# Cross-attention and a mixture of experts on one core: table factors in bf16 pairs, earlier down quarters, two chunks added by DMA, the mask in eight matmuls

## The chip, the cores and the metric

The kernel runs on 1 core of one Trainium2 chip. The metric is the device time of one execution in microseconds (us), lower is better, as the median of several runs.

## The reference

Two layers, both with a residual, on x of 64 x 64 tokens of 128 features (4096 tokens). `_layernorm(x)` has no gain; the second one below has `ln_g` and `ln_b`.

```python
# cross attention: 16 heads of 8 features, 64 queries by 64 keys for each of 64 batches
q, k, v = heads(norm(x) @ Wq.T), heads(ctx @ Wk.T), heads(ctx @ Wv.T)
masked = where(mask, (q @ k.T) * SCALE, -1e9)
weights = softmax(masked) * mask; weights = weights / max(weights.sum(-1), 1e-9)
x = x + (weights @ v) @ Wo.T
# feed-forward: 7 routed experts, 2 for each token, and one shared
h = _layernorm(norm(x), ln_g, ln_b).reshape(Tn, D)
top_vals, top_idx = jax.lax.top_k(h @ Wr, TOP_K); gates = softmax(top_vals)
# place of a choice in its expert; places over CAPACITY (366) are dropped
pos = jnp.sum(jnp.cumsum(onehot, axis=0) * onehot, axis=-1) - 1
ye = (silu(xe @ W1) * (xe @ W3)) @ W2          # for each expert
routed = zeros.at[tok].add(out_slots * gates)
shared = silu(h @ W1s) * (h @ W3s) @ W2s
x = x + routed + shared
```

## The kernel before, in words

Everything is written out by hand for five instruction streams (TensorE, VectorE, ScalarE, GpSimd, and SyncE, which starts most DMAs), which wait for each other on semaphores. Each engine runs its own stream in the order of the code.

**Attention.** 32 tiles of 128 tokens go through a pipeline of 32 steps. In a step TensorE adds the mask's bias to the score banks (L673), adds the scores (L679), weighs the values (L702), transposes the probabilities (L687) and projects (L653 to L657, L711, L718). `score` puts the mask in with 16 bf16 matmuls on parts of 32 rows by 64 columns of the array, two halves of the mask for each of four head groups and two batches. VectorE takes the maximum (L1102) and subtracts it (L1108), ScalarE takes exponentials and copies, GpSimd spreads the keys (L506).

**Units and slots.** The feed-forward runs over 15 units: chunks 0 to 5 of 512 tokens through the shared expert, 7 experts of 366 slots, then chunks 6 and 7. A unit has four up quarters. A slot is `up(n, f)`, six matmuls (L799 to L801) in three products of high and low parts, and the down quarter of the unit before, `down(n - 1, f)` (L830). Slot 4n + f is quarter f of unit n. ScalarE takes silu (L996), VectorE multiplies (`gate_slot`, L1318), and `up` of a slot waits for the gate two slots before. The low part of a shared unit is made by GpSimd (`lower_unit`, L500), of an expert's by VectorE (L1175), after ScalarE has made the high part (L983).

**Routing.** During slots 9 to 22 VectorE ranks each token's two choices and makes a table that says which token sits in which of 21 blocks of 128 slots. For each of 64 tiles of choices, `at_lane` (one-hot over 128 lanes, L1286, eight `place_lanes` of eight tiles) is multiplied on TensorE by `carried` (L776, eight `fill_table`). `carried` is a one-hot over 21 blocks (`at_block`, L1269) times one of five values: tile number, row, and the gate in three bf16 parts. VectorE makes the first two planes (L1276), GpSimd splits the gates (L574 to L578) and makes the other three in eight parts (L582), around its `lower_unit(4)` and `lower_unit(5)`. `TABLE_SLOTS` says after which slot which part is filled. `read_table` (from L1300) reads the table once all eight are in.

**Experts.** GpSimd gathers three blocks of rows for each expert by indirect DMA (L610), four experts ahead; TensorE transposes them (L838); VectorE scales them (L1324) and, behind each expert, weighs its output with the gate (`gate_output`, L1393, the tile ye, two experts deep). GpSimd adds ye to the output rows in DRAM by indirect DMA (L628), three for each expert, and each expert's scatters wait for those before to land. Chunks below `FIRST_ADDED` (5) are added to x by GpSimd (`add_shared`, L569) and stored by SyncE; the others are stored without it, and at the end GpSimd issues a DMA for each that adds the shared output to them (L636). The last of these waits for VectorE's last copy (L1419). The down quarters of unit 5 stand between the up quarters of the first expert.

## Time and profile before

| what | value |
|---|---|
| median of 3 runs | 319.88 us (319.29 to 323.44) |
| the profiled execution's own time | 320.43 us |
| its span, first to last instruction | 318.6 us |
| mean granted TensorE clock | 0.958 |
| busy: TensorE, VectorE, GpSimd, ScalarE | 85%, 71%, 55%, 49% of the span |

Times in rows are us from the span's start. A timeline row has the start, the duration, the engine (PE is TensorE, DVE is VectorE, ACT is ScalarE, POOL is GpSimd), the line, the operation, output <- inputs and their shapes, the count, and in brackets the idle time of the engine before it with what ended it. An f32 matmul of 128 columns has two records. A row of a stretch has the stretch and its length, then busy time and instructions of TensorE's matmuls, its weight loads, VectorE, ScalarE and GpSimd, then the granted clock (1.00 is 2.4 GHz), the share of the DMA engines and GB/s. A row of a group has its line, form and count, then busy us and mean ns of one, then idle time ahead of it. `shared_room` holds at_lane, and later the gathered rows; `scores` and `turned_probs` are banks of PSUM.

### The profile page before, as it was taken

The numbers are of one execution on the slowest core, as the hardware profiler recorded it, in microseconds if no ns is written. First come the engines' busy times: TensorE is split into PE (matmuls) and PEld (weight loads), VectorE is DVE, ScalarE is ACT, GpSimd is POOL, SyncE is SP. The second block draws the span as 40 slices with busy tenths as digits, with TensorE's granted clock in tenths as the row PEclk, the third lists the DMA queues.
The fourth block names the chain that finished last, engine by engine and source line by source line (L and its number), as shares of the span: only waits on it lengthen the run. The fifth ranks groups of instructions, "written<-read, shape, count | busy, mean of one in ns | idle before, by whom it ended". The sixth has DMA issues, their size and how long they took to land.

```text
span 318.6 us, 11888 instructions
## 1 busy us (share of the span) xinstructions
PE 272.3 (85%) x4969; PEld 232.6 (73%) x4969; DVE 224.9 (71%) x478; ACT 157.6 (49%) x310; POOL 175.5 (55%) x331
## 2 busy tenths in 40 slices
PE   3598899999999989985999994789659999999990
PEld 2476677777887777764768883668549999999880
DVE  3958789899999878894756789398625667676420
ACT  3167776677777667866642371124113445443220
POOL 6444434454545454693651325974475787666662
PEclk9969999999999999999999999599958999999998
DMA  7911323333333330013232011011012223322238
GB/s 202 294 37 39 103 70 87 101 103 104 103 106 104 101 101 22 4 43 95 68 113 66 3 33 34 0 35 33 19 49 66 35 42 43 34 27 25 25 30 96
DMA packets 28405, 21.44 MB, mean 67 GB/s; under 512 B 2544, under 2 KB 25328, under 8 KB 28352
## 3 DMA queue, kind: packets, MB, share of 16 engines
q1 hardware_dynamic: 23072, 17.14, 18.6%
q0 software_dynamic: 5280, 3.54, 8.9%
q8 instruction: 40, 0.66, 0.8%
q14 instruction: 13, 0.11, 0.1%
HBM read 14.25 MB, written 6.42 MB: 65 GB/s over the span
## 4 chain that ended last, share of the span: by engine, by line
PE 51%; POOL 13%; DVE 11%; issue 11%; DMA 7%; ACT 3%; POOLq 0%; SPq 0%; DVEq 0%; ACTq 0%
PE turned_probs L687 10%; PE bank L702 7%; POOL out_rows L628 6%; PE scores L679 5%; DMA out_rows<-ye,to_row 5%; PE turned_probs L830 4%; PE scores L673 4%; PE bank L657 4%; PE scores L799 3%; PE scores L800 3%; PE scores L801 3%; POOL shared_room L610 3%; DVE shared_room L1286 2%; PE bank L653 2%; PE bank L718 2%
## 5 line engine op out<-in xcount | busy, mean ns | idle before, releaser
L996 ACT ACTIVATE silu<-scores 128x512 f32<-128x512 f32 (+1 forms) x60 | 32.3, 539 | 87.9 <-PE scores L801 87.9
L1318 DVE TENSOR_TENSOR gated<-silu,scores 128x512 f32<-128x512 f32 (+1 forms) x60 | 36.8, 614 | 43.9 <-ACT silu L996 43.8
L506 POOL TENSOR_TENSOR k_masked<-qk,slot_mask 128x512 f32<-128x512 f32 x32 | 33.3, 1041 | 54.3 <-issue 40.0
L799 PE MATMUL scores<-unit_parts,w_high 128*128 128x512 f32 (+1 forms) x120 | 49.5, 413 | 10.1 <-POOL unit_parts L500 6.5
L1102 DVE TENSOR_REDUCE row_max<-scores 128x16 f32<-128x1024 f32 x32 | 39.2, 1224 | 16.0 <-PE scores L679 15.2
L916 ACT ACTIVATE probs_t<-turned_probs 128x1024 f32<-128x1024 f32 x32 | 32.8, 1023 | 35.7 <-PE turned_probs L687 35.7
L830 PEld LDWEIGHTS turned_probs<-w_sb,gated 128*128 128x128 f32 x336 | 45.4, 198 | 2.3
L830 PE MATMUL turned_probs<-w_sb,gated 128*128 128x128 f32 x336 | 45.9, 281 | 0.0
L800 PE MATMUL scores<-unit_parts,w_high 128*128 128x512 f32 (+1 forms) x120 | 44.7, 373 | 0.0
L801 PE MATMUL scores<-unit_parts,w_low 128*128 128x512 f32 (+1 forms) x120 | 44.7, 372 | 0.0
L628 POOL DMA_INDIRECT out_rows<-ye,to_row x21 | 33.8, 1610 | 14.0 <-DMA out_rows<-ye,to_row 8.0
L1108 DVE TENSOR_TENSOR shared_room<-scores,row_max 128x1024 f32<-128x1024 f32 x32 | 39.2, 1224 | 1.1
L929 ACT ACTIVATE shared_room<-shared_room,exp_scale 128x1024 f32<-128x1024 f32 x32 | 36.5, 1142 | 5.0 <-DVE shared_room L1108 5.0
L687 PE MATMUL turned_probs<-ident,shared_room 128*128 128x128 f32 x256 | 36.0, 284 | 1.2 <-issue 1.2
L702 PEld LDWEIGHTS bank<-v_block,probs_t 128*32 128x32 f32 x2048 | 21.6, 110 | 17.7 <-issue 14.5
L799 PEld LDWEIGHTS scores<-unit_parts,w_high 128*128 128x128 f32 x120 | 23.7, 197 | 13.6 <-issue 11.3
L687 PEld LDWEIGHTS turned_probs<-ident,shared_room 128*128 128x128 f32 x256 | 28.2, 143 | 3.1 <-issue 1.4
L610 POOL DMA_INDIRECT shared_room<-normed,from_row x21 | 21.3, 1015 | 15.3 <-DVE from_row L1305 6.5
L702 PE MATMUL bank<-v_block,probs_t 128*32 128x18 f32 x2048 | 25.4, 187 | 4.2 <-DVE att L1127 2.4
L801 PEld LDWEIGHTS scores<-unit_parts,w_low 128*128 128x128 f32 x120 | 23.4, 195 | 2.8
L800 PEld LDWEIGHTS scores<-unit_parts,w_high 128*128 128x128 f32 x120 | 23.7, 197 | 1.5
L679 PE MATMUL scores<-k_masked,qk 32*64 32x256 f32 x512 | 23.4, 400 | 0.5 <-issue 0.4
(192 smaller groups left out, 486.8 us busy)
## 6 DMA issues: line engine op xcount, KB each, us to landing
w_sb<-in_w SPq DMA_DIRECT2D x21, 256.0 KB, 2.8
xc_t<-in_turned SPq DMA_DIRECT2D x32, 128.0 KB, 2.1
out_rows<-x_sb SPq DMA_DIRECT2D x8, 256.0 KB, 2.3
normed<-t_low SPq DMA_DIRECT2D x4, 256.0 KB, 2.7
normed<-shared_room SPq DMA_DIRECT2D x4, 256.0 KB, 2.4
out_rows<-x_sb POOLq DMA_DIRECT2D x3, 256.0 KB, 5.4
x_sb<-in_x SPq DMA_DIRECT2D x2, 256.0 KB, 4.3
x_sb<-in_x SPq DMA_DIRECT2D x1, 512.0 KB, 5.3
```

The lines of the kernel that those rows point to most:

```text
L628: pool.indirect_dma_start(out, bass.IndirectOffsetOnAxis(ap=to_row[:, s:s + 1].bitcast(U32), axis=0), ye[:, e % 2, k, :], None, compute_op ...
L679: ins = pe.matmul(bank[g][of, 0:J * S], qk[rows, par, 0, of], k_masked[rows, par, :, of], start=False, stop=True, tile_position=(g * 32, b ...
L687: ins = pe.transpose(turned_probs[:, c // 4, c % 4 * P:(c % 4 + 1) * P], probs[:, c * P:(c + 1) * P], ident[:, :])
L702: ins = pe.matmul(bank[6][rows, pair * W:(pair + 1) * W], probs_t[:, pair, rows], v_block[:, slot, quarter // 2, pair, :, :].rearrange("p ...
L799: pe.matmul(into, w_high[:, m % 2, k, columns], high, start=True, stop=False)
L800: pe.matmul(into, w_high[:, m % 2, k, columns], low, start=False, stop=False)
L801: ins = pe.matmul(into, w_low[:, m % 2, k, columns], high, start=False, stop=True)
L830: ins = pe.matmul(down_bank(n, k), gated[:, n % 2, f, k * P:(k + 1) * P], w2_sb[:, e, f, :], start=(f == 0), stop=(f == FB - 1))
L929: act.activation(probs[:, :], shifted[:, :, :].rearrange("p h k -> p (h k)"), ACT.Exp, scale=exp_scale[:, bass.ds(n, 1)]).then_inc(exp_rea ...
L1102: dve.tensor_reduce(row_max[:, :].rearrange("p (g j) -> p g j", j=J), logits_of_rows, X, ALU.max)\
L1108: dve.tensor_tensor(shifted[:, :, :].rearrange("p (g j) k -> p g j k", j=J), logits_of_rows, row_max[:, :].rearrange("p (g j) -> p g j", j ...
L1318: dve.tensor_tensor(gated[:, n % 2, f, 0:width], silu[:, f % 2, 0:width], bank[2 * (f % 2) + 1][:, 0:width], ALU.mult).then_inc(gated_read ...
```

## The change

Four edits. (1) The bf16 factors that are repeated along a row (lo_b, blk_b, vals) are stored twice side by side, and blocks are padded from 21 to 22, so that each repeated operand is read as rows of two adjacent elements. VectorE now splits the gates and makes all five planes, one instruction each, GpSimd none. The fills begin a slot later. (2) All four down quarters of unit 5 stand ahead of the first expert's transposes, and ScalarE empties both last banks there. (3) `FIRST_ADDED` is 6: GpSimd adds chunks 4 and 5 to x behind the first and the second expert's gathers, and only chunks 6 and 7 are added by DMA. (4) The mask goes in with eight matmuls on parts of 64 rows by 64 columns.

```diff
-        lo_b = sb("lo_b", [P, CT], BF16)
-        blk_b = sb("blk_b", [P, CT], BF16)
+        lo_b = sb("lo_b", [P, CT, 2], BF16)
+        blk_b = sb("blk_b", [P, CT, 2], BF16)
...
-        vals = sb("vals", [P, VALS, CT], BF16)
+        vals = sb("vals", [P, VALS, CT, 2], BF16)
...
+        NBP = NB + NB % 2
...
-        carried = sb("carried", [P, CT, VALS, NB], BF16)
+        carried = sb("carried", [P, CT, VALS, NBP], BF16)
...
-        TABLE_SLOTS = {17: (0,), 18: (1, 2), 19: (3,), 20: (4, 5), 21: (6,), 22: (7,)}
+        TABLE_SLOTS = {18: (0,), 19: (1, 2), 20: (3, 4), 21: (5, 6), 22: (7,)}
         AHEAD = 4
-        FIRST_ADDED = 5
+        FIRST_ADDED = 6
...
+        def twice(of):
+            return of.unsqueeze(2).to_broadcast([P, CT, 2])
+        def in_pairs(of):
+            return of.rearrange("p c (n b) -> p c n b", b=2)
...
-            def split_gates():
-                pool.wait_ge(gates_weighed, 1)
...
-            def carry_gates(part):
...
             add_shared(1)
-            split_gates()
             lower_unit(4)
-            pool.wait_ge(blocks_placed, 1)
-            for part in range(4):
-                carry_gates(part)
             add_shared(2)
             lower_unit(5)
-            for part in range(4, CT // LC):
-                carry_gates(part)
             add_shared(3)
...
             for e in range(AHEAD):
                 gather(e)
-
-            add_shared(4)
+                if e < 2:
+                    add_shared(EARLY - 2 + e)
...
-                for c in range(2):
-                    for b in range(2):
-                        for g in range(G):
-                            rows = slice(g * 32, (g + 1) * 32)
-                            pe.matmul(bank[g][b * S:(b + 1) * S, 0:J * S], row_select[rows, c, :],
-                                      mask_bias[rows, c, :].unsqueeze(1).to_broadcast([32, J, S]),
-                                      start=(c == 0), stop=False, tile_position=(g * 32, b * S))
+                for b in range(2):
+                    for g in range(G):
+                        rows = slice(g % 2 * S, (g % 2 + 1) * S)
+                        pe.matmul(bank[g][b * S:(b + 1) * S, 0:J * S], row_select[rows, :],
+                                  mask_bias[rows, :].unsqueeze(1).to_broadcast([S, J, S]),
+                                  start=True, stop=False, tile_position=(g % 2 * S, b * S))
...
+            for k in range(CH):
+                down(EARLY - 1, k)
             transpose_slots(0)
             pe.wait_ge(experts_loaded, 48 * E)
             for e in range(E):
                 for f in range(FB):
                     up(EARLY + e, f)
-                    if e == 0:
-                        down(EARLY - 1, f)
-                    elif f:
+                    if e and f:
                         down(EARLY + e - 1, f - 1)
...
-                    if f == 0 and n >= 2 and not is_expert(n - 2):
-                        empty_bank(chunk_of(n - 2))
+                    if f == 0 and 2 <= n < EARLY:
+                        empty_bank(n - 2)
...
                 if n + 1 == EARLY:
+                    empty_bank(EARLY - 2)
+                    empty_bank(EARLY - 1)
                     split_unit(EARLY)
...
-            def carry_rows():
+            def carry_plane(v):
                 dve.wait_ge(blocks_placed, 1)
-                for v in range(2):
-                    ins = dve.tensor_tensor(carried[:, :, v, :], at_block[:, :, :],
-                                            vals[:, v, :].unsqueeze(2).to_broadcast([P, CT, NB]), ALU.mult)
-                ins.then_inc(carried_ready, 1)
+                dve.tensor_tensor(in_pairs(carried[:, :, v, :]), in_pairs(at_block[:, :, :]),
+                                  vals[:, v, :, :].unsqueeze(2).to_broadcast([P, CT, NBP // 2, 2]), ALU.mult)\
+                   .then_inc(carried_ready, 1)
...
-                dve.tensor_tensor(at_lane[:, part % LANES, :, :], lane_row[:, :].unsqueeze(1).to_broadcast([P, LC, P]),
-                                  lo_b[:, w].unsqueeze(2).to_broadcast([P, LC, P]), ALU.is_equal)\
+                dve.tensor_tensor(in_pairs(at_lane[:, part % LANES, :, :]),
+                                  in_pairs(lane_row[:, :].unsqueeze(1).to_broadcast([P, LC, P])),
+                                  lo_b[:, w, :].unsqueeze(2).to_broadcast([P, LC, P // 2, 2]), ALU.is_equal)\
                    .then_inc(lanes_placed, 1)
```

On GpSimd, in the routing stage (vals are the gate parts, `x_sb<-x_sb,t_low` is add_shared, `unit_parts` is lower_unit), before:

```order
L569 TENSOR_TENSOR x_sb<-x_sb,t_low 128x512
L574 CAST vals<-gates 128x64
L575 TENSOR_TENSOR gate_rest<-gates,vals 128x64
L576 CAST vals<-gate_rest 128x64
L577 TENSOR_TENSOR gate_rest<-gate_rest,vals 128x64
L578 CAST vals<-gate_rest 128x64
L500 TENSOR_TENSOR unit_parts<-h_t,unit_parts 128x512
L582 TENSOR_TENSOR carried<-at_block,vals 128x8x63 x4
L569 TENSOR_TENSOR x_sb<-x_sb,t_low 128x512
L500 TENSOR_TENSOR unit_parts<-h_t,unit_parts 128x512
```

and now:

```order
L574 TENSOR_TENSOR x_sb<-x_sb,t_low 128x512
L505 TENSOR_TENSOR unit_parts<-h_t,unit_parts 128x512
L574 TENSOR_TENSOR x_sb<-x_sb,t_low 128x512
L505 TENSOR_TENSOR unit_parts<-h_t,unit_parts 128x512
L574 TENSOR_TENSOR x_sb<-x_sb,t_low 128x512
```

Split and carried instructions are gone, and lower_unit(4) and (5) stand directly behind an addition.

On VectorE, in slots 14 to 18 (`gated` is a slot's gate, `shared_room<-lane_row,lo_b` are lanes, `carried` planes), from slot 14's gate, before:

```order
L1318 TENSOR_TENSOR gated<-silu,scores 128x512
L1269 TENSOR_TENSOR at_block<-block_row,blk_b 128x1344
L1318 TENSOR_TENSOR gated<-silu,scores 128x512
L1276 TENSOR_TENSOR carried<-at_block,vals 128x64x21 x2
L1318 TENSOR_TENSOR gated<-silu,scores 128x512
L1286 TENSOR_TENSOR shared_room<-lane_row,lo_b 128x1024
L1318 TENSOR_TENSOR gated<-silu,scores 128x512
L1286 TENSOR_TENSOR shared_room<-lane_row,lo_b 128x1024 x2
L1318 TENSOR_TENSOR gated<-silu,scores 128x512
L1286 TENSOR_TENSOR shared_room<-lane_row,lo_b 128x1024
```

and now, from the first split, behind slot 14's gate and the weighing:

```order
L1285 CAST vals<-gates 128x128
L1286 TENSOR_TENSOR gate_rest<-gates,vals 128x64
L1287 CAST vals<-gate_rest 128x128
L1288 TENSOR_TENSOR gate_rest<-gate_rest,vals 128x64
L1289 CAST vals<-gate_rest 128x128
L1253 TENSOR_TENSOR at_block<-block_row,blk_b 128x1408
L1312 TENSOR_TENSOR gated<-silu,scores 128x512
L1260 TENSOR_TENSOR carried<-at_block,vals 128x64x22 x2
L1312 TENSOR_TENSOR gated<-silu,scores 128x512
L1260 TENSOR_TENSOR carried<-at_block,vals 128x64x22 x2
L1312 TENSOR_TENSOR gated<-silu,scores 128x512
L1260 TENSOR_TENSOR carried<-at_block,vals 128x64x22
```

The splits come ahead of at_block, the five planes stand between three gates, and the first lanes follow one gate later than before.

On TensorE, from the last up matmul of unit 5 (128x512) to the first expert's up quarters (128x366), L830 and L811 being the down quarters and L838 and L819 the transposes, before:

```order
L801 MATMUL scores<-unit_parts,w_low 128x512
L830 MATMUL turned_probs<-w_sb,gated 128x128 x4
L838 MATMUL bank<-ident,shared_room 128x128 x3
L799 MATMUL scores<-unit_parts,w_high 128x366
L800 MATMUL scores<-unit_parts,w_high 128x366
L801 MATMUL scores<-unit_parts,w_low 128x366
L799 MATMUL scores<-unit_parts,w_high 128x366
L800 MATMUL scores<-unit_parts,w_high 128x366
L801 MATMUL scores<-unit_parts,w_low 128x366
L830 MATMUL turned_probs<-w_sb,gated 128x128 x4
```

and now:

```order
L782 MATMUL scores<-unit_parts,w_low 128x512
L811 MATMUL turned_probs<-w_sb,gated 128x128 x20
L819 MATMUL bank<-ident,shared_room 128x128 x3
L780 MATMUL scores<-unit_parts,w_high 128x366
L781 MATMUL scores<-unit_parts,w_high 128x366
L782 MATMUL scores<-unit_parts,w_low 128x366
L780 MATMUL scores<-unit_parts,w_high 128x366
```

The four down quarters of unit 5 (sixteen of the twenty matmuls in the second row) now stand together ahead of the transposes.

## Rows read from the trace of the kernel before

**Rows 1.** Busy time of each engine in three stretches, core 0.

```profile
75.00:148.00 73.00, 66.40 (x2084) 53.72 (x2080) 62.11 (x141) 54.17 (x109) 41.68 (x117) 1.00 0.26 74
...
232.00:240.00 8.00, 5.13 (x19) 4.76 (x20) 1.75 (x3) 2.51 (x5) 6.17 (x7) 0.50 0.21 52
...
255.00:275.00 20.00, 20.00 (x146) 19.80 (x145) 14.20 (x31) 9.59 (x21) 16.19 (x13) 1.00 0.30 41
```

**Rows 2.** TensorE in order of time, routing stage.

```profile
182.69 0.48 PE L799 MATMUL scores<-unit_parts,w_high 128*128 128x512 f32 x1
...
184.98 0.47 PE L799 MATMUL scores<-unit_parts,w_high 128*128 128x512 f32 x1
...
192.18 0.50 PE L799 MATMUL scores<-unit_parts,w_high 128*128 128x512 f32 x1
...
201.20 0.77 PE L799 MATMUL scores<-unit_parts,w_high 128*128 128x512 f32 x1 [6.48 <-POOL unit_parts L500]
...
222.58 0.48 PE L799 MATMUL scores<-unit_parts,w_high 128*128 128x512 f32 x1
...
225.32 0.48 PE L799 MATMUL scores<-unit_parts,w_high 128*128 128x512 f32 x1
...
226.78 1.05 PE L830 MATMUL turned_probs<-w_sb,gated 128*128 128x128 f32 x8
```

**Rows 3.** VectorE in order of time, routing stage.

```profile
194.22 0.68 DVE L1318 TENSOR_TENSOR gated<-silu,scores 128x512 f32<-128x512 f32 x1
194.82 1.59 DVE L1269 TENSOR_TENSOR at_block<-block_row,blk_b 128x1344 bf16<-128x1344 bf16 x1
...
205.37 2.29 DVE L1286 TENSOR_TENSOR shared_room<-lane_row,lo_b 128x1024 bf16<-128x1024 bf16 x1
...
222.75 1.22 DVE L1286 TENSOR_TENSOR shared_room<-lane_row,lo_b 128x1024 bf16<-128x1024 bf16 x1
224.88 0.69 DVE L1318 TENSOR_TENSOR gated<-silu,scores 128x512 f32<-128x512 f32 x1 [0.92 <-ACT silu L996]
```

**Rows 4.** A group of VectorE: the cast of 448 elements.

```profile
L1228 DVE CAST one_hot_b<-one_hot 128x448 bf16<-128x448 f32 x1 | 0.4, 393 | 0.0
```

**Rows 5.** GpSimd in order of time, gathers to the second scatter.

```profile
226.97 1.25 POOL L610 DMA_INDIRECT shared_room<-normed,from_row  x1 [6.46 <-DVE from_row L1305]
...
242.59 1.30 POOL L569 TENSOR_TENSOR x_sb<-x_sb,t_low 128x512 f32<-128x512 f32 x1
246.97 0.96 POOL L610 DMA_INDIRECT shared_room<-normed,from_row  x1 [3.08 <-DMA out_rows<-x_sb]
...
250.96 1.63 POOL L628 DMA_INDIRECT out_rows<-ye,to_row  x1 [0.54 <-DVE ye L1393]
253.46 1.61 POOL L628 DMA_INDIRECT out_rows<-ye,to_row  x1 [0.86 <-DVE ye L1393]
```

**Rows 6.** TensorE in order of time, first and second expert.

```profile
232.78 0.90 PE L838 MATMUL bank<-ident,shared_room 128*128 128x128 f32 x3 [4.95 <-DMA shared_room<-normed,from_row]
...
246.21 0.40 PE L799 MATMUL scores<-unit_parts,w_high 128*128 128x366 f32 x1
```

**Rows 7.** The chain that ended last: start, duration, what.

```profile
290.13 3.34 DMA out_rows<-ye,to_row
```

**Rows 8.** VectorE and GpSimd in order of time, end of the program.

```profile
293.61 0.35 DVE L1393 TENSOR_SCALAR ye<-turned_probs,slot_gate 128x128 f32<-128x128 f32 x1
...
310.44 0.29 DVE L1419 COPY x_sb<-turned_probs 128x128 f32<-128x128 f32 x1
...
308.29 4.01 POOL L636 DMA_DIRECT2D out_rows<-x_sb  x3 [2.02 <-DMA out_rows<-ye,to_row]
```

**Rows 9.** TensorE in order of time, one step of the attention.

```profile
86.66 0.43 PE L673 MATMUL scores<-mask_bias,row_select 32*64 32x256 bf16 x16
86.90 0.61 PE L679 MATMUL scores<-k_masked,qk 32*64 32x256 f32 x16
87.44 0.45 PE L702 MATMUL bank<-v_block,probs_t 128*32 128x18 f32 x32
```

97 lines of the change are left out of this document (47 added, 50 removed).

## The prediction

> **What bounds the kernel now.** I read the page first (TensorE is busy for 85% of the span), then the busy time by stretches, then the timelines of single engines where TensorE stands idle, and last the chain that ended last. In the attention, the first row of [rows 1], TensorE is busy for 66.4 of 73 us and VectorE for 62.1, so TensorE leads and VectorE is close behind. In the expert stage, the last row of [rows 1], TensorE is busy for all 20 of 20 us. Between them it loses time in two places.
>
> The first is slot 16 of the shared expert (a slot is one up quarter and the down quarter before it). With nothing in its way a slot takes 2.29 us: 182.69 to 184.98 [rows 2]. Slot 15 starts at 192.18, so slot 16 could start at 194.47, but it starts at 201.20, after 6.48 us for a GpSimd subtraction of unit_parts [rows 2]. That instruction stands behind the five split_gates instructions, which wait for VectorE's gates. After that, slots 17 to 22 wait for VectorE, which compares lanes at 1.22 us each when alone and 2.29 us beside a GpSimd tensor_tensor [rows 3]. So beside such an instruction it pays about 1.07 us.
>
> The second is between the last shared quarter and the first expert. The down quarter that starts at 226.78 takes 1.05 us [rows 2], then TensorE waits 4.95 us for the gathered rows [rows 6]. From 232 to 240 us its granted clock is 0.50, that is 1.2 GHz, against 1.00 (2.4 GHz) elsewhere in rows 1.
>
> The end has two chains of nearly equal length. GpSimd's scatters finish and it issues three adding DMAs from 308.29, 4.01 us for the three [rows 8]. TensorE and VectorE make the last copy, 310.44 + 0.29 = 310.73 [rows 8]. They are coupled: VectorE may write an expert's ye only when the scatters of the expert two before have landed. The last such landing is at 290.13 + 3.34 = 293.47 [rows 7], and the ye that needs it starts at 293.61 [rows 8]: 0.14 us of slack.
>
> **Part 1: the planes and split_gates move to VectorE, in pairs.** GpSimd loses split_gates and eight carry_gates. So lower_unit(4) only needs ScalarE's high part, long there, and slot 16 starts at 194.5 (VectorE's gate before it ends at 194.9 now, and weigh_choices goes behind it): 6.7 us earlier.
>
> What VectorE then does costs this. A two-input instruction costs 1.22 us for 1024 elements and 0.69 for 512 [rows 3], hence 1.04 ns an element and 0.15 us fixed, and the next starts some 0.09 us before the end (194.22 to 194.82 for 0.68). No bf16 two-input instruction of this kernel runs faster than that. But the cast of 448 elements takes 0.393 us [rows 4], where the line gives 0.15 + 448 x 0.00104 = 0.62: VectorE does have a double rate here. The bounds for the paired form are the single rate (1.22 us for lanes, 0.15 + 1408 x 0.00104 = 1.62 for a plane) and the double one (0.69 and 0.88). I take the double, since the single-rate rows all have an operand that repeats one element innermost, which is what the pairs remove.
>
> The Trainium skill, Vector Engine (DVE) Microarchitecture Reference, section 5.1, says that on trn2 two-byte operands with one element repeated as an input run at single rate, and that step 1 with more than one element innermost in every operand doubles it; the 1.22 us of rows 3 agrees with the first half, and no run here shows the second. By that rule the sum is mine; without the doubling it is rival A's.
>
> The walk, in us of the old span: gate 14 ends at 194.2; three weighing and five splitting instructions at about 0.26 each (0.15 fixed and 64 to 128 elements) to 196.3; at_block at 0.80 to 197.1; gate 15 done at 197.8, when slot 17 starts. Planes 0 and 1 with one GpSimd addition beside them, 2 x 0.80 + 1.1, then gate 16 done at 201.1: slot 18. Planes 2 and 3 with GpSimd's lower_unit(5), 1.6 + 1.1, gate 17 at 204.3, plane 4 at 205.1, lanes 0 at 205.7. The fill waits for that: slot 18's own work ended at 203.4, so 2.3 us are idle here, and slot 19 starts at 206.2. From there TensorE leads: four slots at 2.29 and seven fills at 0.45 (225.32 - 222.58 - 2.29 [rows 2]) make 12.3, and slot 23 starts at 218.5, against 225.32. **Term 1: -6.8 us.** With the single rate the same walk has slot 19 at 211.2 and slot 23 at about 224: -1.2.
>
> **Part 2: the last down quarters ahead of the first expert, and two chunks in place of three by DMA.** Four down quarters of 1.05 us or less fit in the 4.95 us in which TensorE waits. Without them the first expert's four up quarters are bound by ScalarE and VectorE, and I expect the clock to stay at 2.4 GHz, since the long wait ahead of its fall is filled. From 232.78 to 246.21 [rows 6] TensorE now needs 13.4 us to reach the second expert. I take 4.0 off (the quarters; the clock's share goes to VectorE's chain), with bounds of 1 and 6. That is not all kept, for the other chain decides. GpSimd's 12 gathers take 242.57 - 226.97 = 15.6 us [rows 5]. The change puts two additions of 1.30 between them, so it is through at 245.2; now it goes on at 246.97, after 3.08 us for the stored chunk [rows 5]. In the new order chunk 5 is added some 7 us before that point, so its store is hidden. So 1.8 is gained. The first two scatters then no longer wait 0.54 and 0.86 us for ye (0.3 of this is issue) [rows 5], as ye comes 4 us earlier: 1.1 more. I take 2.7 in all. Each later scatter follows its forerunner, so 2.7 is carried to the end, and the slack of 0.14 holds TensorE to 2.7 + 0.14. If the cover of the gathers were gone, the four quarters would cost their 4 us again.
>
> In the tail the scatters land at 305.6 and the last copy is done at 307.9. Now the third DMA is issued at 308.29 + 2 x 1.34 = 311.0 and the span ends 7.6 us later. Then the second and last is issued at 307.9: -3.1 with the same 7.6. One transfer less in the queue may give up to 1 more. **Term 2: -3.5 us** (bounds -1 and -4.2).
>
> **Part 3: the mask in eight matmuls.** Now 16 matmuls of 256 columns start at 86.66 and the scores at 86.90 [rows 9]: 0.24 us for two rounds of eight side by side. The new ones take half the array's rows, so only four fit side by side, and the order in which they stand makes about three rounds: +0.12. They also have another tile shape than the score matmuls: from 86.90 to 87.44 the float32 scores, with two passes of double length, and the change of shape behind them take 0.54 us [rows 9], of which 4 x 0.12 is rounds, so a change of shape is near 0.06. Against this stand half as many instructions. The bounds over 32 steps are -0.12 x 32 = -3.8 and +0.18 x 32 = +5.8; some of the upper end is hidden where VectorE is late. **Term 3: +1.3 us**, chosen near the middle.
>
> Here the Trainium skill, TensorEngine Tiling (Array Packing), Key Properties, speaks against the change: to change the tiling mode drains the engine, which the new shape does once more in each step. The 0.06 us that rows 9 leave open agree with it; by it alone the term is 0.06 x 32 = +1.9 us, without it it falls to the rounds less the instructions saved.
>
> The rest (mask tables, 110 columns for 105, a smaller mask load) I set at nothing: it is at the start beside the x loads, or 5 columns of 110.
>
> **Sum.** 320.43 - 6.8 - 3.5 + 1.3 = 311.4 us for the profiled execution. The median of the runs is 0.55 below that execution, so 310.9, and I say 311.0.
>
> **Rivals.** A: the pairs give no double rate. For it: no two-input row at that rate. Against: rows 4. Then 320.4 - 1.2 - 3.5 + 1.3 = 317.0, or 316.5 against the median.
>
> A': the pairs give half of the doubling, because one short pair is read again and again. Lanes then take (1.22 + 0.69) / 2 = 0.96 us, and slot 23 starts midway between the two walks, at 221.3, which is -4.0: 320.4 - 4.0 - 3.5 + 1.3 = 314.2, so 313.7. For it and against it there is no row. The Trainium skill, Vector Engine (DVE) Microarchitecture Reference, section 5.2, has a rule of this kind: a port keeps its full rate only where it reads runs of at least two adjacent 4-byte words, and a pair of bf16 is one word; no run here shows it.
>
> B: the end does not gain. The additions put chunk 1's gathers 1.3 and the next 2.6 us later, TensorE waits for them, its clock falls to 1.2 GHz once more, and ye comes no earlier; then GpSimd keeps only a little of its 1.8 us. For it: the clock of rows 1. Against: TensorE is in work until about 0.7 us before the rows land. 320.4 - 6.8 - 0.7 + 1.3 = 314.2, so 313.7.
>
> C, slower: the mask's eight matmuls run one after another. Place: every attention step. Price: 8 rounds of 0.12 = 0.96 in place of 0.24, +0.72 x 32 = 23.0: 320.4 - 10.3 + 23.0 = 333.1, so 332.6. It turns the gain into a loss from 10.3 / 32 = 0.32 us a step on. Against it: rows 9 show matmuls on separate parts of the array side by side.
>
> **Chances.** My forecast 0.68 (308 to 313.5 by itself), A 0.09, A' 0.07, B 0.12, C 0.04. A measurement of this kernel can tell about 2% from no change, so the bound is 313.5 us. Faster: 0.63 of the first, and 0.07 from A' and B, whose times lie at that bound: 0.70. Slower: C, 0.04. The rest is 0.26. The range of 306 to 316.8 reaches below to the bounds of terms 2 and 3 and above to A, and leaves C out.
>
> **What would show it.** Right: slot 16 starts within 0.2 us of slot 15's end; the paired lanes take near 0.7 us alone and planes near 0.9; TensorE idles some 2 us before the first fill; no wait for a stored chunk on GpSimd; the quarters lie in the wait for the gathers with the clock at 1.00; mask to scores takes 0.25 to 0.45 us. Wrong: lanes at 1.2 us, an attention longer by over 4 us, a clock of 0.50 at the first expert, or scatters that wait for ye.

## The result, and the profile after

The changed kernel takes 305.86 us (median of 4 runs, 303.83 to 307.71) where the kernel before takes 319.59 in the same comparison (4 runs, 318.76 to 323.44). The ratio is 0.9547, with a 95% interval of 0.9446 to 0.9647: faster. Medians here and below are of all runs, while ratios leave out a run that lies over 1.5% above the fastest of its kernel (one of u_mask, two of m_split, one of u_down5). The forecast of 311.0 had the sign right and was 5.1 us too high, and the time lies 0.14 us below the range of 306 to 316.8. The profiled execution took 303.83 us, with a span of 302.1. It is the fastest of the four, so the profiled pair differs by 16.6 us where the medians differ by 13.7: a stretch in the table below can hold up to 3 us that are of this pair alone.

Two marks cut both spans: the start of slot 11 of the shared expert (182.69 in [rows 2]) and the start of slot 23 (225.32).

| stretch, us | before | after | difference | forecast |
|---|---|---|---|---|
| start to slot 11 | 182.69 | 178.49 | -4.20 | +1.3 (term 3) |
| slot 11 to slot 23 | 42.63 | 34.81 | -7.82 | -6.8 (term 1) |
| slot 23 to the end | 93.28 | 88.80 | -4.48 | -3.5 (term 2) |

So the largest miss lies in the stretch with the attention, where nothing but the mask was changed. The busy time in the stretches of [rows 1], after:

```profile
75.00:148.00 73.00, 66.16 (x1905) 51.23 (x1905) 61.40 (x142) 52.39 (x105) 40.78 (x113) 1.00 0.26 74
...
220.00:232.00 12.00, 8.45 (x42) 7.70 (x42) 5.42 (x10) 4.64 (x10) 9.53 (x11) 0.86 0.32 83
232.00:240.00 8.00, 8.00 (x58) 7.90 (x57) 5.54 (x12) 4.05 (x10) 6.48 (x6) 1.00 0.26 52
255.00:275.00 20.00, 19.53 (x138) 19.00 (x137) 14.28 (x31) 8.31 (x18) 13.83 (x10) 1.00 0.30 31
```

From 232 to 240 us TensorE was busy for 5.13 of the 8 us at 1.2 GHz, and is now busy for all 8 at 2.4 GHz (granted clock 1.00). But the expert stage now begins 12 us earlier, so this stretch holds later work; the start of the first expert lies from 220 to 232 us, where the mean granted clock is 0.86. TensorE in the routing, against [rows 2]:

```profile
187.98 0.50 PE L780 MATMUL scores<-unit_parts,w_high 128*128 128x512 f32 x1 [0.18 <-DVE gated L1312]
...
190.28 0.48 PE L780 MATMUL scores<-unit_parts,w_high 128*128 128x512 f32 x1
...
193.67 1.16 PE L811 MATMUL turned_probs<-w_sb,gated 128*128 128x128 f32 x8 [1.78 <-DVE gated L1312]
...
200.75 0.56 PE L757 MATMUL bank<-carried,shared_room 128*128 128x110 bf16 x8 [1.36 <-DVE shared_room L1270]
...
213.30 0.48 PE L780 MATMUL scores<-unit_parts,w_high 128*128 128x512 f32 x1
```

Slot 16 (190.28) follows slot 15 by 2.30 us, and the wait of 6.48 us is gone. VectorE is late next, with 1.78 us for a gate and 1.36 us for the first lanes. VectorE, against [rows 3]:

```profile
192.13 0.89 DVE L1253 TENSOR_TENSOR at_block<-block_row,blk_b 128x1408 bf16<-128x1408 bf16 x1
...
193.54 2.38 DVE L1260 TENSOR_TENSOR carried<-at_block,vals 128x1408 bf16<-128x1408 bf16 x2
...
196.44 1.68 DVE L1260 TENSOR_TENSOR carried<-at_block,vals 128x1408 bf16<-128x1408 bf16 x2
...
199.93 0.68 DVE L1270 TENSOR_TENSOR shared_room<-lane_row,lo_b 128x1024 bf16<-128x1024 bf16 x1
```

The paired lanes take 0.68 us (1.22 in [rows 3]) and a plane of 1408 elements 0.84 to 0.89. These are near the 0.69 and 0.88 that the prediction gave the double rate.

The border between the shared expert and the first expert, against [rows 6]:

```profile
216.47 3.84 PE L811 MATMUL turned_probs<-w_sb,gated 128*128 128x128 f32 x32 [0.64 <-DVE gated L1312]
220.78 0.55 PE L819 MATMUL bank<-ident,shared_room 128*128 128x128 f32 x3 [0.47 <-DMA shared_room<-normed,from_row]
223.41 0.40 PE L780 MATMUL scores<-unit_parts,w_high 128*128 128x366 f32 x1 [2.09 <-DVE unit_parts L1158]
...
226.31 0.84 PE L819 MATMUL bank<-ident,shared_room 128*128 128x128 f32 x3
...
230.53 0.40 PE L780 MATMUL scores<-unit_parts,w_high 128*128 128x366 f32 x1 [0.99 <-DVE unit_parts L1158]
```

The four quarters take 3.84 us of what was a wait of 4.95. The second expert starts 9.75 us after the gathered rows are turned (220.78), where it was 13.43. The three transposes at 226.31 take 0.84 us and those at 220.78 take 0.55: the granted clock is 0.57 from 224 to 228 us, behind the wait of 2.09 us. GpSimd, against [rows 5] and [rows 8]:

```profile
233.02 0.94 POOL L593 DMA_INDIRECT shared_room<-normed,from_row  x1 [0.30 <-issue]
...
236.82 1.63 POOL L611 DMA_INDIRECT out_rows<-ye,to_row  x1 [0.30 <-issue]
238.76 1.59 POOL L611 DMA_INDIRECT out_rows<-ye,to_row  x1 [0.31 <-issue]
...
293.36 1.38 POOL L619 DMA_DIRECT2D out_rows<-x_sb  x1 [2.64 <-DMA out_rows<-ye,to_row]
295.53 1.28 POOL L619 DMA_DIRECT2D out_rows<-x_sb  x1 [0.79 <-DVE x_sb L1418]
```

The gather that stands behind the wait for the stored chunk (233.02, the thirteenth) follows after 0.30 us of issue, where it waited 3.08 us. The first scatters no longer wait for ye, and the span ends 6.6 us after the last issue.

Last, a step of the attention, against [rows 9]:

```profile
91.48 0.42 PE L655 MATMUL scores<-mask_bias,row_select 64*64 64x256 bf16 x8
91.83 0.69 PE L661 MATMUL scores<-k_masked,qk 32*64 32x256 f32 x16
92.45 0.74 PE L684 MATMUL bank<-v_block,probs_t 128*32 128x18 f32 x64
```

From mask to scores there are 0.35 us, where there were 0.24: 0.11 us more, near the 0.12 that the forecast gave the extra rounds. Steps are counted here from one of VectorE's 32 row maxima (row_max) to the next, which gives 31. An undisturbed one, the short length that recurs, takes 3.82 us against 3.64. Yet the 31 steps take 124.68 us where they took 128.16, so the stage is not made of undisturbed steps. The experiments ask where that comes from.

### The profile page after: what moved, and what is told of

Read it like the earlier page. It is cut to its first block, busy times and chain, and to the rows that moved or that the text cites. A ratio compares the mean times of both kernels' runs of the same rounds, so it can differ in the third digit from the quotient of the medians.

```text
span 302.1 us, 11359 instructions
## 1 busy us (share of the span) xinstructions
PE 270.5 (90%) x4713; PEld 227.3 (75%) x4713; DVE 219.5 (73%) x486; ACT 158.2 (52%) x310; POOL 158.8 (53%) x316
## 4 chain that ended last, share of the span: by engine, by line
PE 57%; DVE 14%; DMA 10%; issue 8%; POOL 5%; ACT 3%; POOLq 0%; SPq 0%; DVEq 0%; ACTq 0%
PE turned_probs L669 10%; DMA out_rows<-ye,to_row 8%; PE bank L684 6%; PE scores L661 6%; PE turned_probs L811 5%; PE scores L780 4%; PE scores L782 4%; PE scores L781 4%; PE bank L640 4%; PE scores L655 4%; PE bank L636 2%; POOL out_rows L611 2%; PE bank L700 2%; PE bank L637 2%; DVE gated L1312 2%
## 5 line engine op out<-in xcount | busy, mean ns | idle before, releaser
L780 PE MATMUL scores<-unit_parts,w_high 128*128 128x512 f32 (+1 forms) x120 | 48.4, 403 | 4.6 <-DVE unit_parts L1158 3.8
L811 PEld LDWEIGHTS turned_probs<-w_sb,gated 128*128 128x128 f32 x336 | 43.0, 191 | 5.1 <-DVE gated L1312 3.0
L811 PE MATMUL turned_probs<-w_sb,gated 128*128 128x128 f32 x336 | 43.9, 275 | 2.4 <-DVE gated L1312 2.4
L781 PE MATMUL scores<-unit_parts,w_high 128*128 128x512 f32 (+1 forms) x120 | 44.1, 367 | 0.0
L611 POOL DMA_INDIRECT out_rows<-ye,to_row x21 | 33.0, 1574 | 13.2 <-DMA out_rows<-ye,to_row 8.0
L780 PEld LDWEIGHTS scores<-unit_parts,w_high 128*128 128x128 f32 x120 | 23.1, 193 | 8.0 <-issue 5.5
L684 PE MATMUL bank<-v_block,probs_t 128*32 128x18 f32 x2048 | 24.3, 187 | 3.2 <-DVE att L1110 2.9
L781 PEld LDWEIGHTS scores<-unit_parts,w_high 128*128 128x128 f32 x120 | 23.2, 193 | 1.4
```

Of the source, the lines that this page charges most:

```text
L611: pool.indirect_dma_start(out, bass.IndirectOffsetOnAxis(ap=to_row[:, s:s + 1].bitcast(U32), axis=0), ye[:, e % 2, k, :], None, compute_op ...
L684: ins = pe.matmul(bank[6][rows, pair * W:(pair + 1) * W], probs_t[:, pair, rows], v_block[:, slot, quarter // 2, pair, :, :].rearrange("p ...
L780: pe.matmul(into, w_high[:, m % 2, k, columns], high, start=True, stop=False)
L781: pe.matmul(into, w_high[:, m % 2, k, columns], low, start=False, stop=False)
L811: ins = pe.matmul(down_bank(n, k), gated[:, n % 2, f, k * P:(k + 1) * P], w2_sb[:, e, f, :], start=(f == 0), stop=(f == FB - 1))
```

## The experiments

The kernels ran in four groups, each on one chip with its own runs of the kernel before, whose medians were 319.48, 318.49, 318.59 and 317.58 us. So kernels of different groups are compared by their ratio to it; a thousandth is 0.32 us. The changed kernel, repeated in the last group (after_again), has 0.957 (0.9532 to 0.9609), and that is what the others are held against; in the first comparison it had 0.9547, so differences of 0.002 between groups are too small to read. The stretches are of one execution each.

### The mask

u_mask puts the sixteen matmuls back, m_split doubles the number and nothing else, m_half has eight of the old shape and leaves out the second half of the mask, a_mask makes the change alone, in the kernel before.

```diff
# m_split, in the changed kernel
-    pe.matmul(bank[g][b * S:(b + 1) * S, 0:J * S], row_select[rows, :], ... start=True, ...)
+    for h in range(2):
+        of = slice(h * J // 2 * S, (h + 1) * J // 2 * S)
+        pe.matmul(bank[g][b * S:(b + 1) * S, of], row_select[rows, :], ... start=(h == 0), ...)
# m_half, in u_mask
-                for c in range(2):
+                for c in range(1):
```

> The changed kernel with the mask put in by sixteen matmuls of 32 rows again, and with its three-plane load, bias and selects; all else as changed. By the third term of the prediction (the eight matmuls of 64 rows cost 0.04 us a step more, 1.3 us in all) this is 1 to 1.5 us faster than the changed kernel. By the first rival (half as many instructions relieve TensorE's instruction stream, the first ten slots' 4.2 us come from that) it is 3 to 4.5 us slower, and the steps of 3.7 us are mixed again with steps of 3.9 to 4.0. By the second rival (the 4.2 us are the length of the half clock at the start and other chance of one execution) it is within 1 us, and its first seven attention steps vary by up to 3 us from one run to another as those of the changed kernel do; the earlier start gives back 0.8 us at most.

> The changed kernel with each of the eight mask matmuls of 256 columns cut into two of 128: sixteen instructions again, with the tile shape, the columns, the mask load, the bias and the selects of the changed kernel. By the theory that the number of TensorE instructions counts (its instruction stream runs short; first eight attention steps 31.1 to 32.0 us with eight matmuls and 32.6 to 34.5 with sixteen) the first eight steps take 32.5 us or more, with steps of 4.2 to 5.3 us among them, and the whole is 1.5 to 2.6 us slower than the changed kernel. By the theory that it is the shape, the load or the start (64 rows of mask at once, 8 KB for 24, two selects for four) the first eight steps stay at 31.1 to 32.0 us, most steps at 3.82, and the whole is within 1 us of the changed kernel.

> The changed kernel with the old 32-row mask matmuls and its load and selects, but only the eight for the first half of the mask in each step: the second half of the mask is left out. If the number of instructions counts, the first eight steps take 31 us or less and the whole is 1.5 us or more faster than the kernel with sixteen (309.15), near the changed kernel's 305.9 or up to 4 us under it, as a step also has one round of 0.12 us and no change of tile shape in place of the 0.35 us (clean step 3.6 in place of 3.82, VectorE's 3.6 a step is then the bound). If the number does not count, the steps fall only by 0.12 us (3.8 us in all at most) against the kernel with sixteen and its long steps of 4.2 to 5.3 us in the first eight stay.

> The kernel before with nothing changed but the mask (eight matmuls of 64 rows, its load, bias and selects). By the prediction's third term it is 1.3 us slower than the kernel before. By what undoing it in the changed kernel gave (3.3 us slower without it) it is 3.3 us faster, if the parts add up: the start 0.6 us earlier, the first eight steps 2 to 3 us shorter, the rest within 0.5.

| kernel | mask matmuls a step | median us | ratio (95% interval) | to slot 11 | 31 steps |
|---|---|---|---|---|---|
| u_mask | 16, 32 rows | 309.15 | 0.9683 (0.9626 to 0.9740) | 181.32 | 126.63 |
| m_split | 16, 64 rows, half columns | 309.23 | 0.9670 (0.9613 to 0.9727) | 182.47 | 128.23 |
| m_half | 8, 32 rows | 304.66 | 0.9567 (0.9523 to 0.9610) | 178.62 | 123.83 |
| a_mask | 8, 64 rows | 316.53 | 0.9938 (0.9910 to 0.9966) | 180.22 | 123.28 |
| after_again | 8, 64 rows | 304.03 | 0.9570 (0.9532 to 0.9609) | 177.87 | 123.52 |

At equal shape the number of instructions counts. m_split has the changed kernel's tile shape, columns, load and selects, and an undisturbed step of 3.84 us against 3.82; yet its 31 steps take 4.7 us more than those of after_again, and 2.0 more than those of the slowest execution with eight. Its ratio is that of u_mask, 0.0100 or 3.2 us above after_again, though the two intervals only just stay apart (0.9609 and 0.9613). Its first eight steps took 33.49 us, over the bound of 32.5 that was set for this theory; but a_swap, also with sixteen, took 31.73 for them, so that mark by itself does not tell the two apart. Undisturbed, its mask and scores stand 0.37 us apart:

```profile
92.90 0.44 PE L657 MATMUL scores<-mask_bias,row_select 64*64 64x128 bf16 x16
93.27 0.69 PE L663 MATMUL scores<-k_masked,qk 32*64 32x256 f32 x16
```

What the extra instructions cost stands elsewhere in the step. In u_mask, two steps one after the other:

```profile
89.22 1.08 PE L685 MATMUL bank<-v_block,probs_t 128*32 128x18 f32 x64
...
93.20 0.74 PE L685 MATMUL bank<-v_block,probs_t 128*32 128x18 f32 x64
```

The same 64 small matmuls (18 columns each) take 1.08 us and then 0.74, without a wait for any engine. Such halts, and idle times that the profile ascribes to "issue", come in some steps only: 19 of 31 steps before, 18 in u_mask, 13 in m_split and 11 in the changed kernel are over 3.95 us. Over all executions the 31 steps take 125.5 to 128.2 us with sixteen mask matmuls (four executions), 123.3 to 126.2 with eight of 64 rows (ten) and 121.4 to 122.7 with four (three, below); the first two ranges overlap a little. The clock is not the reason in u_mask: its granted clock is 1.00 in all 31 steps, and it takes 126.63 us, where six executions with eight that also have 1.00 throughout take 123.4 to 126.2.

But the number is not all. Taken beyond 31 undisturbed steps, the 31 steps are 6.2 us too long with eight of 64 rows (mean of ten), 9.2 in m_split, 13.9 with sixteen of 32 rows (mean of three), and 11.6 in m_half, which has eight. m_half was expected near the changed kernel or up to 4 us under it, since its undisturbed step is 3.62 us, with 31 us or less for the first eight steps; it is equal to it, with 31.30. So its shorter step is not kept, and what takes it back was not tested. VectorE, busy for 61.40 of 73 us, is one candidate. a_mask gave 2.0 us where 3.3 were expected. Its 31 steps took 4.9 us less than those of the kernel before, of which 2.6 can be the spread between executions (a_swap, with the old mask, took 125.52). Its trace also has a granted clock of 0.85 from 135 to 150 us and 0.81 from 150 to 165, and slot 11 comes 44.5 us after the last row_max where it was 41.3.

### The planes

> The changed kernel with the same planes, all on VectorE, but each factor a single element spread along the row as before, in place of pairs. If the pair is what brings the double rate, a lanes instruction takes 1.22 us and not 0.68, a plane 1.6 and not 0.8 to 0.9, the lanes that TensorE fills with come later, and the kernel is 5.6 us slower than the changed one (the difference of -6.8 and -1.2 in the prediction's first term). If the gain of the slots 10 to 22 is that the lower part of unit 4 no longer queues behind the gates' split on GpSimd, and the planes fit into VectorE's idle time at any rate, it is 0 to 2 us slower, with slot 16 as early as in the changed kernel.

> The kernel before with GpSimd's lower part of unit 4 ahead of the split of the gates, all else as it is (single rate planes, half of them on GpSimd). Slot 16 then starts at about 194.5 of the old span in place of 201.2. By the theory that this one wait is the middle's loss, most of 6.7 us is gained, 4 us or more of the time. By the prediction's walk (VectorE's lanes at 1.22 us and GpSimd's products with their lockout of 1.07 us each are late next, and TensorE waits for them at the table fills) the gain is 0 to 2 us and slot 23 starts at 223 or later: the rate of the pairs is what pays.

```diff
# u_pairs, in the changed kernel (likewise for carried and at_block)
-    lo_b[:, w, :].unsqueeze(2).to_broadcast([P, LC, P // 2, 2]), ALU.is_equal)
+    lo_b[:, w, 0].unsqueeze(2).to_broadcast([P, LC, P]), ALU.is_equal)
# a_swap, in the kernel before
-            split_gates()
             lower_unit(4)
+            split_gates()
```

u_pairs: 314.09 us, ratio 0.9837 (0.9784 to 0.9891), and 42.69 us from slot 11 to slot 23, where the changed kernel has 34.81 and the kernel before 42.63. That is 8.5 us slower than the changed kernel by the ratios, where 5.6 were expected; some 2 us of it lie behind the first fill, where TensorE's clock falls after a long wait for lanes (see term 1 below). a_swap: 313.02 us, ratio 0.9843 (0.9799 to 0.9887), and 37.62 us. The VectorE rows of u_pairs:

```profile
190.38 1.63 DVE L1253 TENSOR_TENSOR at_block<-block_row,blk_b 128x1408 bf16<-128x1408 bf16 x1
191.92 0.68 DVE L1311 TENSOR_TENSOR gated<-silu,scores 128x512 f32<-128x512 f32 x1
192.52 3.63 DVE L1259 TENSOR_TENSOR carried<-at_block,vals 128x1408 bf16<-128x1408 bf16 x2
...
202.77 1.21 DVE L1269 TENSOR_TENSOR shared_room<-lane_row,lo_b 128x1024 bf16<-128x1024 bf16 x1
```

With one element repeated, the same compare takes 1.63 us and not 0.89, and lanes 1.21 and not 0.68. The pair brings the double rate, and without it the move to VectorE gains nothing: its price eats what the vanished wait gives. But a_swap shows that this wait needed no move at all. Two lines of GpSimd's order alone give 5.0 of the 7.8 us at the single rate, against the 0 to 2 us expected by the prediction's walk. All later slots start earlier too, and the fills lose only part of that:

```profile
206.10 4.04 DVE L1286 TENSOR_TENSOR shared_room<-lane_row,lo_b 128x1024 bf16<-128x1024 bf16 x2
```

This row of a_swap shows the slowdown beside GpSimd: two lanes, 2.44 us when alone, take 4.04 beside its products.

### The end

> The changed kernel with the last dense unit's down quarters back between the first expert's up quarters, ScalarE's emptying of the two banks as before, and both added chunks behind the four gathers; the addition by DMA of two chunks stays. By the prediction's second term, in which TensorE and GpSimd each hold the end, TensorE's 4.0 us come back: 3 to 4.5 us slower than the changed kernel, and the stretch from the first to the second expert's first up is again over 13 us. By the rival (GpSimd's chain of gathers and scatters alone sets the end, and it has lost its wait for a stored chunk by the second added chunk) it is under 1.5 us slower.

> The changed kernel with only one chunk added in the gathers' room and FIRST_ADDED at 5, so that one chunk less goes by DMA addition (its down quarters stay ahead of the expert). By the prediction GpSimd's 1.8 us wait for the stored chunk comes back behind the gathers, and the end follows it by 1.0 to 1.8 us, less where TensorE's second expert is later than GpSimd. By the rival (the end is TensorE's, its slack covers GpSimd) it is within 0.5 us, and the last copies fall to the same place; it would then be the downs alone that bring the second term.

> The changed kernel with FIRST_ADDED at 5 and one chunk added after the first gather (that alone measured as the changed kernel, 305.7 to 305.9), and the last down quarters back between the first expert's up quarters: against that run this tells the place of the quarters alone, without a change of GpSimd's order. By the prediction's coupling (TensorE gains 4.0, GpSimd's chain lets only 2.7 of it through, and its own gain, here kept, is from the missing wait for the stored chunk) the time is 308.5 to 310. By the rival (TensorE's loss at the first expert hardly moves the scatters; the wait for the stored chunk on GpSimd was what the end hung on, and the other undoing lost 7.6 us by bringing a 3.1 us wait and later gathers back) it is 305.7 to 307.

> The changed kernel with its whole second part undone: quarters between the first expert's ups, ScalarE's emptying as before, chunk 4 added behind all four gathers, FIRST_ADDED at 5; the mask and the pairs stay. By the prediction's second term it is 3.5 us slower than the changed kernel, by the stretch after slot 23 of the two traces 4.5 (93.28 against 88.80), so 309 to 310.5. By the rival, that a start of the expert stage that comes earlier makes the parts of it collide more (the earlier gathers wait for what comes no earlier), it is 6 us slower or more, as the two partial undoings were.

> The changed kernel with FIRST_ADDED at 5 and one chunk added after the first gather, its bank emptied by ScalarE ahead of the expert as in the changed kernel, and the last unit's quarters between the first expert's ups: against u_down5 (314.8) only the emptying of chunk 4's bank is earlier. If the 9 us of that run were the late emptying (GpSimd stood 7.88 us behind t_low between the first and the second gather), this one is 307 to 310, and what is left against the changed kernel is the quarters' own place, 1 to 4 us by the prediction's bounds. If the quarters' place is what costs, it stays above 312.

```diff
# quarters back (u_down, u_down5, u_down6, u_tail)
-            for k in range(CH):
-                down(EARLY - 1, k)
...
-                    if e and f:
+                    if e == 0:
+                        down(EARLY - 1, f)
+                    elif f:
# early emptying kept (u_down6)
-                    empty_bank(EARLY - 1)
# one chunk between the gathers (u_added, u_down5, u_down6), FIRST_ADDED = 5
-                if e < 2:
+                if e < 1:
```

| kernel | quarters | chunk 4's bank emptied | chunk 4 added | median us | ratio (95% interval) | slot 23 to the end |
|---|---|---|---|---|---|---|
| after_again | ahead | early | between gathers | 304.03 | 0.9570 (0.9532 to 0.9609) | 89.1 |
| u_added | ahead | early | between gathers | 305.72 | 0.9580 (0.9531 to 0.9628) | 89.9 |
| u_down6 | back | early | between gathers | 308.07 | 0.9690 (0.9651 to 0.9729) | 92.9 |
| u_tail | back | late | behind them | 308.76 | 0.9711 (0.9673 to 0.9750) | 93.5 |
| u_down | back | late | behind them, with chunk 5 | 313.48 | 0.9822 (0.9767 to 0.9877) | 98.3 |
| u_down5 | back | late | between gathers | 314.76 | 0.9899 (0.9862 to 0.9936) | 99.9 |

u_tail restores the old end and has 93.5 us there, where the kernel before has 93.28: the second part is worth 4.5 us. The second added chunk is worth nothing that can be measured (u_added, expected 1.0 to 1.8 us slower): with chunk 4 alone between the gathers the thirteenth gather also follows after 0.30 us, so the wait for the store is gone without it. Of the pieces, the quarters' place gives 3.5 to 3.8 (u_down6 against u_added and after_again), though GpSimd has no wait for the store there. Why that does not help alone, GpSimd of u_down6 shows:

```profile
235.17 0.94 POOL L593 DMA_INDIRECT shared_room<-normed,from_row  x1 [0.30 <-issue]
239.19 1.63 POOL L611 DMA_INDIRECT out_rows<-ye,to_row  x1 [3.08 <-DVE ye L1391]
```

It is done with its gathers at 236.1 and then waits 3.08 us for ye, which hangs on the first expert. The wait for the store has only changed its name: u_down6 is 0.7 us under u_tail by the ratios, less than their intervals can tell. So GpSimd's half of the change gains next to nothing without TensorE's. The other half alone, quarters ahead and chunk 4 added behind the gathers, was not run.

u_down and u_down5 undid more than was meant, and both came out far from what was expected: u_down 8.0 us slower than the changed kernel (3 to 4.5 expected), u_down5 at 314.76 us (308.5 to 310 expected). In u_down5 the addition stands between the gathers while ScalarE still empties the bank behind the expert's first silu:

```profile
226.88 1.27 POOL L574 TENSOR_TENSOR x_sb<-x_sb,t_low 128x512 f32<-128x512 f32 x1 [7.88 <-ACT t_low L993]
```

That wait holds back all the gathers behind it; TensorE then waits 3.43 us for the second expert's rows, and its granted clock is 0.50 from 233 to 236 us. In u_down the two additions stand behind the gathers, the second waits 4.64 us for its t_low, and the wait of 3.08 us for the store follows. One emptying moved ahead takes 0.0209 off the ratio, 6.7 us.

### Versions beyond the change

> The changed kernel with the mask in four matmuls of 64 rows by 128 columns of weights, each for all 128 rows of a group's scores, in place of eight of 64 by 64. The array is in use as long by it (two at a time, four columns' worth of rounds less by overlap), the number of instructions falls by four in a step. If the number counts as from sixteen to eight at one shape (309.2 to 305.9, 0.12 us a step for eight), this gives half of it again: 1.2 to 2 us faster than the changed kernel, 304 to 304.7. If what counts is that the stream keeps ahead, and eight is already enough, it is within 0.7 us of it; a wide tile that keeps all columns busy and cannot overlap with the scores would cost 0.1 us a step, 3 us in all.

> The changed kernel with the table fills one slot later (none at slot 18, two each at 19 to 22). TensorE waits 1.36 us for lanes at slot 19 in the changed kernel and 1.8 us for VectorE's gate at slot 17. If the wait at slot 19 is only the fill standing too early, it goes and the time is 1 us lower. If VectorE is the bound of these slots (28.8 of 35 us busy) it turns up behind the next slots, and the time is within 0.5 us.

> The four wide mask matmuls and the later table fills together, as a version that may beat both kernels: the sum of the two, 303 to 305 us, if each gives what its first theory says, and 305.5 to 306 if neither does.

> The changed kernel once more, beside the runs of this call. If the fall below the range is the kernel's and not one chip's or one call's, the ratio is again 0.950 to 0.962, which is 303.5 to 306.5 us where the kernel before takes 319. If its attention was short by chance of one execution (theory of chance), the first eight steps take over 32.5 us and the 31 steps over 126.5 us, as they do with sixteen mask matmuls; by the theory of the number of instructions they take 31.1 to 32.2 and 123.3 to 126.

> The four wide mask matmuls and the later table fills once more, beside the changed kernel. If both of its edits pay, it is 2.5 to 4 us faster than the changed kernel of this call; if the last call's chip was only faster (its kernel before was 0.9 us below the call of the changed kernel), it is within 1.5 us.

```diff
# v_four
-                for b in range(2):
-                    for g in range(G):
-                        ... pe.matmul(bank[g][b * S:(b + 1) * S, 0:J * S], row_select[rows, :], ...
+                for g in range(G):
+                    ... pe.matmul(bank[g][:, 0:J * S], row_select[rows, :, :].rearrange("p b s -> p (b s)"), ...
# v_late
-        TABLE_SLOTS = {18: (0,), 19: (1, 2), 20: (3, 4), 21: (5, 6), 22: (7,)}
+        TABLE_SLOTS = {19: (0, 1), 20: (2, 3), 21: (4, 5), 22: (6, 7)}
```

v_four: 303.52 us, ratio 0.9559 (0.9504 to 0.9614), the same as the changed kernel within the interval. Its slot 11 starts at 176.02, but its end took 91.1 us from slot 23, with a granted clock of 0.95 from 246 to 300 us where after_again has 0.99; so in one trace the gain is there and is lost again, and its worth alone is not settled. v_late: 302.99, ratio 0.9516 (0.9462 to 0.9570), and 33.23 us from slot 11 to slot 23 (-1.6): the first fill stood too early. Its ratio's interval overlaps that of after_again, so it is the stretch that shows it. Together (v_best): 302.04, ratio 0.9476 (0.9419 to 0.9533), under the 303 to 305 expected, and in the last group (best_again), beside the changed kernel's 304.03, 301.78 us with 0.9514 (0.9469 to 0.9559). That is some 2.3 us under the changed kernel by the medians of one group, less than the 2.5 to 4 us expected, and the two intervals overlap. Both medians of this version lie below every run of the changed kernel; its slowest run (304.10) does not. In its trace the wait at the first fill is gone, and a step's four mask matmuls leave the 31 steps at 121.42 us.

## Why the prediction was right or wrong

**Term 3, the mask (+1.3): the step that failed.** The prediction priced what stands in the 0.24 us between mask and scores, and wrote "Against this stand half as many instructions." without a price of its own: what the saved instructions are worth was put at nothing. The rounds came near their price (+0.11), and an undisturbed step is 0.18 longer. But halts elsewhere in the steps shrank by more than that. Of this, eight instructions less at equal shape are worth about 0.12 us a step (128.23, the one execution of m_split, less 124.59, the mean of the ten with eight, over 31). The rest came with the change from 32 to 64 rows, and m_half leaves open what it is. Undoing the mask costs 3.6 us by the ratios (u_mask), doubling the number alone 3.2 (m_split); making the change alone gives 2.0 (a_mask). So the term is -2 to -3.6, with the other sign. That is inside its bounds of -3.8 and +5.8, but the value was chosen near their middle, where no row spoke for the middle. The stage of the kernel before showed it: the step that the prediction read is one of the short ones, while the mean of its 31 steps is 4.13 us. Of the 4.2 us in the profiled pair 0.8 are the start and 2.8 the first seven steps, and a part is chance: over all executions slot 11 starts at 181.46 us with sixteen (mean of four) and at 178.94 with eight (mean of ten), 2.5 us apart. The granted clock from 13 to 75 us was 0.94 before and 0.97 after. It is below 1.00 in the first two steps only, which took 4.24 and 4.82 us at 0.74 and 0.52 in the kernel before and 4.24 and 4.31 at 1.00 in u_mask, so about 0.5 us may be the clock's.

The range was also narrower than its own terms. The prediction says that it "reaches below to the bounds of terms 2 and 3", but 311.0 with term 3 at -3.8 and term 2 at -4.2 is 305.2. The measured 305.86 lies inside that and outside the stated 306.

The Trainium skill, TensorEngine Tiling (Array Packing), Key Properties, says that a change of the tiling mode drains the engine. The trace agrees in size: mask to scores grew by 0.11 us, which the rounds (0.12) fill alone, and the undisturbed step by 0.18, which leaves the 0.06 us that the prediction weighed for it. That the drain is what takes them is not shown, and a price of the undisturbed step was not what decided.

**Term 1, the planes (-6.8): mechanism right, 1 us too small.** The stretch measured -7.8. The walk had slots 17, 18, 19 and 23 at 197.8, 201.1, 206.2 and 218.5 of the old span. Measured, with the 4.2 us of the earlier stretch added, they are 198.8, 201.1, 205.3 and 217.5. Slot 17 came 1.0 later than in the walk and slot 18 made up for it; the 1.0 us gained is nearly all the first fill, whose wait was 1.36 and not 2.3 us. The double rate is shown by u_pairs. The reason given from [rows 4] was weak, since that row is a cast with one input and from float32; the other one, the repeated element that the pairs remove, is what u_pairs confirms. Rival A's walk (-1.2) measured +0.06: its slot 19 at 211.2 came at 210.8 of the old span, but from there to slot 23 it took 14.62 us, where TensorE's own time was put at 12.3. The walk left out the clock: behind TensorE's wait of 4.79 us for lanes (204.13 in u_pairs) the granted clock is 0.50 from 204 to 208 us. What was wrong too is what lies behind slot 16: a_swap gains 5.0 us at the single rate.

The Trainium skill, Vector Engine (DVE) Microarchitecture Reference, section 5.1, gives the single rate to a repeated element and the double to several elements in step; 1.63 and 0.89 us for one compare agree. Section 5.2, by which a pair of one word would lose part of that rate (rival A'), does not show here: 0.68 us is the full double.

**Term 2, the end (-3.5): mechanism right, 1 us too small.** u_tail measures -4.5. TensorE's gain is 3.7 (13.43 to 9.75), near the 4.0 taken; GpSimd's chain from first gather to the first issue of an adding DMA fell from 81.32 to 78.41, -2.9 for -2.7. The tail after the last issue fell from 7.6 to 6.6 us, the whole of the "up to 1 more" of which the term had taken 0.4. Of the two added chunks the second was not needed for it (u_added). That the clock would stay at 2.4 GHz was wrong in this execution: it is 0.57 from 224 to 228 us, behind the wait of 2.09 us for the split rows. In u_mask the same wait of 2.09 us stands there (226.20) and the clock stays at 1.00 from 222 to 231 us, so that wait alone does not bring the fall.

Rival B (the additions between the gathers make TensorE wait and its clock fall) is seen only where the emptying is late, in u_down5. Rival C did not occur: mask to scores takes 0.35 us, not 0.96.

## What to carry to other kernels

Where an engine with many short instructions leads, read the mean step over the whole stage beside one clean step (here 4.13 beside 3.64 us). The difference is a cost that the clean step does not show; part of it went with the number of instructions here, and fewer, larger ones gained though their clean step was longer. Before work is moved to another engine to free a queue, try the order of that queue: the two lines of a_swap gave most of what the move gave. When one edit is undone, its partners must be undone with it: an addition between the gathers without the early emptying cost 6.7 us, more than the 4.5 that the whole part brings.

## What the runs showed of the hardware

Two things were not expected. Eight matmuls (with their weight loads) more in each step, in the same columns of the same tile shape, cost 0.02 us in the undisturbed step and about 0.12 us in the mean, by the one execution of m_split. The profile's busy time hides part of it, as a group of 64 matmuls is shown as 1.08 and not 0.74 us long (u_mask). Why the engine halts there was not tested. The instruction queue's own transfers are 40 packets (0.66 MB) before and in m_split and 38 (0.62 MB) after, which would fit a late fetch of instructions; but m_half has 38 too and 11.6 us beyond its undisturbed steps, so that cannot be the whole. And the clock's falls differ between executions of nearly equal kernels (0.81 from 150 to 165 us in a_mask, where the kernel before has 1.00), and beside it the way from the last row_max to slot 11 is 3.2 us longer there. Differences of 2 to 3 us in a stretch of one trace are therefore not read as an effect here unless the ratios show it too.
